# Causal attention on two 64-row tiles of TensorE, in pairs of heads, with 32-bit operands

**Trace summary.** One profiled execution on the slowest core, in us unless ns is written; L12 is line 12 of the kernel. 1 busy time (PEld: TensorE's weight loads), 2 busy tenths in 40 slices (PEclk: granted clock), 3 DMA queues, 4 the chain that ended last, 5 costly groups with the idle time before them and its releaser, 6 DMA issues.

```text
span 952.8 us, 21646 instructions
## 1 busy us (share of the span) xinstructions
PE 880.1 (92%) x6355; PEld 681.7 (72%) x6355; DVE 613.2 (64%) x1337; ACT 549.7 (58%) x1007; POOL 473.3 (50%) x723
## 2 busy tenths in 40 slices
PE   5988789999999999989897999999899999999993
PEld 5877344545544554459886888888799999999992
DVE  5888976877777877648745456444356656566552
ACT  4655166766766666778832333333267777777772
POOL 3445443444444544499005668311558178078751
PEclk9999899999999999999998999999999999999997
DMA  6778564535446256110001234101441432211420
GB/s 213 237 241 226 152 171 132 140 87 138 132 91 151 86 137 137 25 56 2 1 1 61 89 122 133 51 23 40 160 137 38 139 112 88 101 45 35 143 95 13
DMA packets 82158, 99.69 MB, mean 105 GB/s; under 512 B 12461, under 2 KB 77742, under 8 KB 81072
## 3 DMA queue, kind: packets, MB, share of 16 engines
q1 hardware_dynamic: 76048, 68.42, 26.4%
q0 software_dynamic: 6048, 30.45, 9.0%
HBM read 62.70 MB, written 36.51 MB: 104 GB/s over the span
## 4 chain that ended last, share of the span: by engine, by line
PE 73%; issue 8%; SPq 5%; DMA 5%; POOL 3%; DVE 3%; ACT 1%; POOLq 0%; DVEq 0%; ACTq 0%
PE ps L1341 15%; PE ps L1273 12%; PE ps L1211 7%; PE ps L1182 6%; PE ps L1197 6%; SPq L445 4%; DMA arena<-m_rows 3%; PE ps L1351 3%; PE ps L1352 3%; PE ps L1326 3%; POOL arena L551 3%; PE ps L1145 2%; PE ps L1354 2%; PE ps L1183 2%; PE ps L1297 2%
## 5 line engine op out<-in xcount | busy, mean ns | idle before, releaser
L913 DVE TENSOR_REDUCE negmax<-ps 128x1 f32<-128x384 f32 (+3 forms) x384 | 212.8, 598 | 66.8 <-PE ps L1183 66.1
L750 ACT ACTIVATE arena<-ps 128x512 f32<-128x512 f32 (+2 forms) x384 | 177.8, 530 | 71.8 <-PE ps L1197 70.1
L1182 PE MATMUL ps<-arena 96*128 96x384 bf16 (+3 forms) x512 | 142.8, 306 | 6.4 <-issue 5.1
L1197 PE MATMUL ps<-arena 99*128 99x256 bf16 (+3 forms) x512 | 132.2, 301 | 15.1 <-DMA arena<-m_rows 14.5
L1341 PE MATMUL ps<-w_split,xh 128*128 x456 | 125.6, 384 | 0.3 <-issue 0.3
L1273 PE MATMUL ps<-sx_hi,w_split 128*128 128x512 f32 x320 | 102.0, 401 | 9.3 <-DVE sx_lo L992 9.3
L1183 PE MATMUL ps<-mask_q,ident_bf 128*128 128x128 bf16 x512 | 104.3, 223 | 0.0
L1211 PE MATMUL ps<-arena 128*32 128x512 f32 (+3 forms) x1024 | 95.9, 446 | 1.3 <-POOL arena L608 1.3
L1341 PEld LDWEIGHTS ps<-w_split,xh 128*128 128x128 f32 x456 | 83.1, 190 | 13.1 <-issue 0.5
L1182 PEld LDWEIGHTS ps<-arena 96*128 96x128 bf16 x512 | 49.5, 98 | 50.1 <-DVE negmax L913 31.0
L606 POOL TENSOR_TENSOR idle<-zeros 128x1 f32<-128x1 f32 x128 | 24.7, 193 | 114.4 <-ACT arena L750 108.5
(11 more groups left out here) (183 smaller groups left out, 2163.1 us busy)
## 6 DMA issues: line engine op xcount, KB each, us to landing
arena<-qk_parts SPq DMA_DIRECT2D x384, 64.0 KB, 2.8
raw<-in_w_sets POOLq DMA_DIRECT2D x7, 2176.0 KB, 9.0
qk_parts<-arena SPq DMA_DIRECT2D x32, 384.0 KB, 2.6
arena<-in_x SPq DMA_DIRECT2D x16, 512.0 KB, 5.2
rows_rest<-template SPq DMA_DIRECT2D x8, 645.0 KB, 6.2
rows_in<-template SPq DMA_DIRECT2D x8, 640.0 KB, 3.4
arena<-rows_rest SPq DMA_DIRECT2D x38, 129.0 KB, 2.1
arena<-rows_in SPq DMA_DIRECT2D x38, 128.0 KB, 2.2
```

What stands on the lines that cost most here:

```text
L750: act.activation(probs[j][:, h:h + n], ps[:, 3 + t[1] % SLOTS, 0:n * w].rearrange("p (h n) -> p h n", h=n), ACT.Exp, scale=SCALE).then_inc ...
L913: v.tensor_reduce(nm[:, h:h + n, i:i + 1], ps[:, t[1] % SLOTS, 0:n * w].rearrange("p (h n) -> p h n", h=n), AX_X, ALU.max, negate=True).th ...
L1182: pe.matmul(dst, q_st[q][0:SR, h0 + a, i * P:w], k_st[q][0:SR, h0 + a, 0:w], start=True, stop=False)
L1197: mm = pe.matmul(ps[:, 3 + t[1] % SLOTS, a * w:(a + 1) * w], k_st[q][0:SM, h0 + a, j * P:(j + 1) * P], q_st[q][0:SM, h0 + a, j * P:S], sta ...
```

**Old kernel.**

| What | Before |
|---|---|
| Median of three runs | 957.87 us |
| The profiled execution's own time, its span | 954.57 us, 952.8 us |
| Busy: PE, DVE, ACT, POOL | 880.1, 613.2, 549.7, 473.3 us |
| Stretch 80 to 120 us: PE busy, granted clock | 30.34 of 40 us, 0.87 |
| Stretch 200 to 300 us: PE, DVE, ACT busy, granted clock | 97.50, 77.35, 68.59 of 100 us, 1.00 |
| Chain that ended last: PE; queue of the sync engine; DMA | 73%; 5%; 5% |

**Computes.**

```python
# x: (8, 512, 256); 16 heads of 16; 7 routed experts of 704, one shared
def attn(x):
    q, k, v = (split_heads(x @ w + b) for w, b in ((w_q, b_q), (w_k, b_k), (w_v, b_v)))
    scores = einsum('bhsd,bhtd->bhst', q, k) * 0.25
    scores = where(triu(ones(S, S), k=1), -inf, scores)
    out = einsum('bhst,bhtd->bhsd', softmax(scores), v)
    return merge_heads(out) @ w_o + b_o

x = layernorm(x + attn(x))
# ffn: a shared SwiGLU expert, and for each token the best of 7 (top 1 by sigmoid of the router)
x = layernorm(x + ffn(x))
```

**Patch.** Heads are taken in pairs, one on rows 0 to 63 of TensorE and one on rows 64 to 127. Each holds two 32-bit (fp32r) parts in 48 rows, and two rows of maxima. A unit now covers two banks of PSUM, so that a quad has six units in each pass instead of twelve; M and S units share three pairs of banks in rotation. The mask stays one bf16 matmul over all 128 rows for each head and block. VectorE and ScalarE work on both banks in one instruction. Loops over batch entries are written out. Each x tile is loaded once instead of twice, and the projection makes two parts with one operation each instead of three with four. The sync engine's order becomes: place the maxima of quad g, wait for the last S unit of quad g, load the stack of quad g+4 with eight DMAs instead of twelve, then place the maxima of quad g+1 with two DMAs instead of one.

```diff
-K_PARTS = (0, 0, 1, 1, 0, 2)
-Q_PARTS = (0, 1, 0, 1, 2, 0)
+NPART = 2
+SR = (NPART + 1) * DH
+SM = SR + NPART
+HALF = P // 2
...
+        M_UNITS = ((3, 0, 1), (3, 1, 1), (2, 0, 1), (2, 1, 1), (1, 0, 2), (0, 0, 2))
+        S_UNITS = ((0, 0, 1), (0, 1, 1), (1, 0, 1), (1, 1, 1), (2, 0, 2), (3, 0, 2))
+        S_LAG, M_TURN, V_LAG = 2 * U, U + 2, 2 * U - 2
+        def m_slot(s):
+            return 2 * (2 * s % 3)
+        def s_slot(s):
+            return 2 * ((2 * s + 1) % 3 if s < UNITS else 1 + s % 2)
...
+            def load_stack(g):
+                b, q = divmod(g, NQ)
+                wait(sp, scored, U * (g - NQ + 1))
+                for side, st in ((0, q_st[q]), (1, k_st[q])):
+                    for f in range(2):
+                        heads = slice(q * QH + f * PAIRS, q * QH + (f + 1) * PAIRS)
+                        both, to = qk_parts[side, b, heads], HALF * f
+                        sp.dma_start(st[to:to + NPART * DH].bitcast(F32), both.rearrange("h d t n -> (d t) h n")
                                      ).then_inc(stack_loaded[q], 16)
+                        sp.dma_start(st[to + NPART * DH:to + SR].bitcast(F32),
+                                     both[:, :, HIGH_AT[side]].rearrange("h d n -> d h n")
+                                     ).then_inc(stack_loaded[q], 16)
+            def place_max(g):
+                sp.wait_ge(m_copied, g + 1)
+                for f in range(2):
+                    to, n = HALF * f + SR, NPART * PAIRS * NT
+                    sp.dma_start(q_st[g % NQ][to:to + NPART].rearrange("p r n -> p (r n)").bitcast(F32),
+                                 m_rows[n * f:n * (f + 1)].bitcast(F32)
+                                 ).then_inc(m_placed, 16)
...
-            def stacks(b):
-                for q in range(NQ):
-                    if q < 2:
-                        load_stack(b, q + 2)
-                    elif not (isinstance(b, int) and b == B - 1):
-                        load_stack(b + 1, q - 2)
-                    place_max(b, q)
-                fill(b)
+            for g in range(QUADS):
+                if g % NQ == 0 and g:
+                    for m in range(4):
+                        sp.wait_ge(parts_stored[m], 16 * min(g // NQ + 2, B))
+                place_max(g)
+                if g + NQ < QUADS:
+                    load_stack(g + NQ)
+                if g % NQ == 2:
+                    fill(g // NQ)
...
+                    if unit(s - 2, S_LAG):
+                        pe.wait_ge(exped, s - 2 - S_LAG + 1)
+                    else:
+                        wait(pe, max_found, s - 2)
+                    for r in range(n):
+                        for f in range(2):
+                            rows = slice(HALF * f, HALF * f + SR)
+                            pe.matmul(ps[:, m_slot(s) + f, r * w:(r + 1) * w], q_st[q][rows, r0 + r, i * P:w],
+                                      k_st[q][rows, r0 + r, 0:w], start=True, stop=False)
+                        for f in range(2):
+                            mm = pe.matmul(ps[:, m_slot(s) + f, r * w + i * P:(r + 1) * w], sel[:, 0], above[:, 0],
+                                           start=False, stop=True)
                     mm.then_inc(max_scored, 1)
...
                     if u == 0:
+                        pe.wait_ge(m_placed, 32 * (g + 1))
+                    if s <= UNITS:
+                        pe.wait_ge(max_found, s)
+                    else:
+                        pe.wait_ge(exped, s - 2 - S_LAG + 1)
+                    for r in range(n):
+                        for f in range(2):
+                            rows = slice(HALF * f, HALF * f + SM)
+                            mm = pe.matmul(ps[:, s_slot(s) + f, r * w:(r + 1) * w], k_st[q][rows, r0 + r, j * P:(j + 1) * P],
+                                           q_st[q][rows, r0 + r, j * P:S], start=True, stop=True)
                     mm.then_inc(scored, 1)
```

More of the change, by code:

```diff
@@ L112, in block_kernel @@
         place[0] = 0
-        x_in = [carve(NT * D).rearrange("p (n c) -> p n c", n=NT) for _ in range(2)]
         xT_hi = [carve_r(f"xT_hi{i}", KD * S)[:].rearrange("p (k n) -> p k n", k=KD) for i in range(2)]
         xT_lo = [carve_r(f"xT_lo{i}", KD * S)[:].rearrange("p (k n) -> p k n", k=KD) for i in range(2)]
-        qk32 = [carve(S) for _ in range(AR)]
+        parts = [carve_r(f"parts{m}", NPART * S)[:].rearrange("p (t n) -> p t n", t=NPART) for m in range(4)]
         assert place[0] <= RAW
@@ L119, in block_kernel @@
         v_all = carve(B * NT * D).rearrange("p (b n c) -> p b n c", b=B, n=NT)
[L121 to L125, removed]
+        q_st = [carve_r(f"q_st{i}", PAIRS * S)[:].rearrange("p (r n) -> p r n", r=PAIRS) for i in range(NQ)]
+        k_st = [carve_r(f"k_st{i}", PAIRS * S)[:].rearrange("p (r n) -> p r n", r=PAIRS) for i in range(NQ)]
+        v_ext = [carve(QH * S // 4).rearrange("p (n h d) -> p n h d", n=NT, h=QH) for _ in range(2)]
         assert place[0] <= WORK
@@ L175, in block_kernel @@
         ident = sb("ident", [P, P])
-        ident_bf = sb("ident_bf", [P, P], BF16)
         zeros = sb("zeros", [P, P])
-        mask_q = sb("mask_q", [P, P], BF16)
+        tables = sb("tables", [P, 1, 2, P], BF16)
+        sel, above = (tables[:, :, i] for i in range(2))
         before = sb("before", [P, P], BF16)
@@ L223, in block_kernel @@
         pool_step = sem("pool_step")
-        x_loaded = [sem(f"x_loaded{i}") for i in range(2)]
+        x_loaded = [sem(f"x_loaded{b}") for b in range(B)]
         x_turned = sem("x_turned")
@@ L230, in block_kernel @@
         v_projected = sem("v_projected")
-        qk_read = sem("qk_read")
-        rest_made = sem("rest_made")
-        mid_made = sem("mid_made")
+        high_made = sem("high_made")
         low_made = sem("low_made")
         v_kept = sem("v_kept")
-        parts_stored = [sem(f"parts_stored{i}") for i in range(AR)]
-        x_again = [sem(f"x_again{i}") for i in range(2)]
+        parts_stored = [sem(f"parts_stored{i}") for i in range(4)]
         xb_made = sem("xb_made")
@@ L322, in block_kernel, with unit, quad_at @@
         h_banks = ps[:, 4:6].rearrange("p a n -> p (a n)")[:, 0:KI * P].rearrange("p (k n) -> p k n", k=KI)
-        qk_rows = QH * DH
-        qk_store = qk_parts.rearrange("w t r n -> w r t n")
         block = ctx.enter_context(nc.Block())
-        M_UNITS = [(i, h, n) for i in range(NT) for n in (2 if i < NT // 2 else 1,) for h in range(0, QH, n)]
-        S_UNITS = [(j, h, n) for j in range(NT) for n in (1 if j < NT // 2 else 2,) for h in range(0, QH, n)]
+        M_UNITS = ((3, 0, 1), (3, 1, 1), (2, 0, 1), (2, 1, 1), (1, 0, 2), (0, 0, 2))
+        S_UNITS = ((0, 0, 1), (0, 1, 1), (1, 0, 1), (1, 1, 1), (2, 0, 2), (3, 0, 2))
         U = len(M_UNITS)
[L335 to L350, removed]
+        UNITS = U * QUADS
+        S_LAG, M_TURN, V_LAG = 2 * U, U + 2, 2 * U - 2
+        S_DONE = {1: 0, 3: 1, 4: 2, 5: 3}
+        PV_STEPS = {S_LAG + 4: 0, S_LAG + 6: 1, S_LAG + 7: 2, S_LAG + 8: 3}
+        O_COPY, O_TURN, O_KEEP = S_LAG + 9, S_LAG + 10, S_LAG + 11
+        STEPS = UNITS + O_KEEP - U + 1
+        def m_slot(s):
+            return 2 * (2 * s % 3)
+        def s_slot(s):
+            return 2 * ((2 * s + 1) % 3 if s < UNITS else 1 + s % 2)
+        def unit(s, lag=0):
+            return divmod(s - lag, U) if 0 <= s - lag < UNITS else None
+        def quad_at(s, lag):
+            return (s - lag) // U if (s - lag) % U == 0 and 0 <= s - lag < UNITS else None
         LOW_LAG, PROJ_LAG, STD_LAG, NORM_LAG, X1_LAG, LOGIT_LAG = 1, 2, 3, 4, 5, 6
@@ L377, in tile_at, with batches @@
             return s - lag if 0 <= s - lag < RT else None
[L379 to L403, removed]
+        def batches(turn, project):
+            turn(0)
+            turn(1)
+            for b in range(B):
+                project(b)
+                if b + 2 < B:
+                    turn(b + 2)
@@ L406, in _, with rounds, load_x @@
+        FIRST_STEPS = (UNITS + 8, UNITS + 10, UNITS + 13, UNITS + 15, UNITS + 16, UNITS + 17)
+        assert len(FIRST_STEPS) <= LOGIT_LAG and FIRST_STEPS[2] > UNITS + S_LAG and FIRST_STEPS[-1] < STEPS
+        def rounds(body, residual=None):
+            for s in range(STEPS):
+                body(s)
+                if s in FIRST_STEPS and residual:
+                    tile_step(residual, FIRST_STEPS.index(s))
         @block.sync
         def _(sp):
+            def load_x(b):
+                sp.dma_start(xb[:, b * NT:(b + 1) * NT], x[b * NT:(b + 1) * NT].rearrange("n p c -> p n c")
+                             ).then_inc(x_loaded[b], 16)
+            load_x(0)
@@ L408, in _ @@
             sp.dma_start(wqkv, w_qkv.rearrange("p k n -> p (k n)")).then_inc(wqkv_in, 16)
[L411 to L425, removed]
@@ L430, in _ @@
                 sp.dma_start(dst, src).then_inc(consts_in, 16)
[L431 to L445, removed]
-                                     ).then_inc(stack_loaded[q], 16)
```

(156 more changed lines are left out.)

194 lines of the change are left out of this document (77 added, 117 removed).

**Estimate beforehand.** The prediction took TensorE, busy 97.5 of 100 us in attention, as the bound. Its sum was 958 - 54 (attention) - 10 (projection) + 151 (stall) + 28 (clock) = 1073 us, with a range of 1005 to 1140 us.

**Effect.** Run time went up by 40.2%.

The changed kernel takes 1345.6 us (median of four, 1331.9 to 1346.0), the kernel before 957.4 us in the same comparison: 1.402 times as long, 95% interval 1.393 to 1.412. The forecast was 1073 us with a range of 1005 to 1140, so the direction was right and the size was not.

What follows compares the result with a forecast made beforehand.

Steps and rivals of the forecast that it cites:

- the clock: In attention after each stall: some microseconds at half clock, put at 1.0 us a quad, 28 us, an estimate.
- the gain that did not come: In attention: halved score streaming and merged reductions and exponentials give 1.25 us a step, 262 us, a gain of 54 us.
- the stall: On the sync queue: placing behind the next load leaves TensorE idle 5.4 us before 28 of the quads, 151 us.
- the projection: Before attention: a lighter projection, without its last wait, gives some 10 us.
- The condition: In attention's score matmuls: what they stream is halved only if the two row tiles overlap; part of the 54 us gain.

**Why the direction was right and the size wrong.**

**Main cause.** The changed kernel takes 388 us more (1345.6 against 957.4 us), and two things make up nearly all of it. First, TensorE stands still before 28 of the 32 quads, because the placing of the next quad's maxima is queued behind a load that waits for this quad's last scores: 192.6 us of idle time, where it was 14.5 us. Second, the granted clock is at half speed through nearly all of attention (0.53 to 0.56 from 140 to 800 us, 0.99 to 1.00 before). Of attention's 717 us, 525 are not this wait; at the 10.0 us that a quad takes at full clock once the stall is gone, 32 quads would be 320 us. So the clock costs some 205 us. The account: +178 us of stall, +205 us of clock, +18 us because a quad needs more of TensorE than before even at full clock (320 against 316 - 14.5 us), -12 us in the projection, in all 389 us. The 205 and the 18 us are estimates, worked out from these numbers. Against the sum of the forecast the clock is 177 us more, the gain that did not come 72 us, the stall 27 us, and the projection 2 us less: 274 us of the 273 by which it was off.

**The stall was read rightly, and priced somewhat low.** The prediction took from the old trace that a load DMA holds the queue for 0.49 us, that a placing takes 3.4 us to the matmul, and that eight loads and two placings come between two quads: a chain of 6.7 us, of which a step of 1.3 us would be hidden, so 5.4 us of stall and 151 us in all. The trace has a chain of 7.27 us in the stall looked at, with only 0.5 us of it hidden, and 192.6 us over 28 quads, 6.9 us each: 178 us more than before. The old kernel with nothing but this order took 1249.2 us against 964.7, and the changed kernel with the placing put ahead of the load lost the wait but for 4.8 us.

**The clock was the term of the sum that was mis-sized: 28 us forecast, some 205 us measured.** The prediction put 1.0 us a quad on it, for some microseconds at half clock after each stall, as if the clock came back soon whatever TensorE did next. With the old score matmuls on 96 and 99 rows it does: in the old kernel with the stall added, the clock fell at each stall and was full again some 10 us later, 0.76 on the mean. With the new matmuls and the same kind of stall the mean is 0.53. Two runs show that few rows are enough for that. The old kernel with its score matmuls on 48 and 51 rows, no stall added and TensorE busy for 100 of 100 us, ran attention at 0.50 and took 1300.6 us against 965.3. The changed kernel without the stall, and with both heads of a pair on one 64-row tile, never waited either and had 0.57 in the middle of attention, with falls from full to half while TensorE was busy for 4 of 4 us. On two tiles and without the stall, the changed kernel took 977.7 to 1173.3 us in four executions, at mean clocks of 0.963 to 0.758; so its own pairs can hold the full clock, and do not always. The stalls see to it that the clock is lost: with the stalls kept but filled by matmuls over all 128 rows, it rose to 0.91 and the time fell to 1220.9 us, for more work. The Trainium skill, in "TensorE: Matmul & The Clock Gate", section "What's actually happening", ties the clock to how busy TensorE is. The trace with 48 rows disagrees: busy without a gap, at 0.50. The measurement decides.

**The gain of 54 us was not there.** The prediction halved what the score matmuls stream, "if the two row tiles overlap", took TensorE off the bound and put a step at 1.25 us, from the busy time of VectorE. At full clock a step takes 10.0 / 6 = 1.67 us, and TensorE is still the bound. The condition held; what failed is that the prediction put nothing on the price of going between row tiles and the whole array. With both heads on one tile a pair of 512 columns takes 0.66 us to its masks instead of 0.43, so the second tile's 512 columns, 0.21 us, are all but free. Pairs of 128, 256, 384 and 512 columns take 0.26, 0.31, 0.38 and 0.43 us: the columns once, at 2.4 GHz, and about 0.21 us fixed. The masks are dearer too: two take 0.21 us between matmuls on row tiles, and took 0.06 us each before. A pair of 512 columns with its masks is at 0.64 us, and two heads took 0.54 us before. Over a quad at full clock the score matmuls and masks take 6.4 us of TensorE, from start to start, where they took 6.1 us, though the columns streamed one after another fell from 10240 (4.3 us at 2.4 GHz) to 5120; the transposes of a quad take 0.3 us more as well. Eight pairs of bf16 matmuls of 256 columns, put into the same kernel one behind the other, took 0.79 us: there the fixed part is nearly gone. The Trainium skill, in "TensorE: Matmul & The Clock Gate", section "Part 3: Packing small matmuls", has matmuls on row tiles run concurrently. The trace agrees, by the bf16 pairs and by the fp32r pairs. "TensorEngine Tiling (Array Packing)", section "Key Properties", in the Trainium skill says that a change of tiling mode drains TensorE. The trace agrees in kind: a pair of 256 columns takes 0.31 us to its masks when it stands behind masks, and 0.21 us when it stands behind another pair. How much of the fixed part is drain and how much a weight load that nothing hides, no run took apart.

**The projection** was forecast 10 us lighter; attention begins at 90.27 instead of 102.26 us, 12 us.

**Left open.** Why the stall-free kernel keeps a full clock in one execution and has a lower mean in another was not found. Whether two tiles of 48 rows count for the clock as 96 rows was not tested by itself; the runs fit it, since the same matmuls kept on one tile had 0.53 to 0.57 in every 100 us of attention from 200 us on. That the clock would hold with the load placed right and the stacks on more rows was not tried.

**What to carry to other kernels.**

Before a transfer on the critical path is queued, look at what stands ahead of it in the same queue and what that waits for: here two calls in the wrong order put 6.9 us before 28 of 32 quads, and swapping them took it out. Read the busy share of TensorE together with its granted clock, and be ready for a rewrite whose matmuls use fewer rows, even at the same columns, to cost the clock as well. Count how often a kernel goes between row tiles and the whole array, and put a price on each time: here it was larger than the columns saved. And read what a matmul costs at several widths before saying that two of them do not overlap: at one width a fixed cost can look like a second stream.

**What the hardware did that was not expected.**

- Granted clock and rows: with bf16 score matmuls on 96 and 99 rows the middle of attention ran at 1.00, with 48 and 51 rows at 0.50, at the same columns and 97.5 and 100 us of 100 busy. Attention took 664 instead of 316 us.
- Row tiles with fp32r between full-height matmuls: pairs on rows 0 to 47 and 64 to 111 took 0.26, 0.31, 0.38 and 0.43 us for 128, 256, 384 and 512 columns. The second matmul is free, and the fixed 0.21 us takes the gain away. Eight pairs of 256 columns in bf16, one behind the other, took 0.10 us each.
- Work that computes nothing can save time: 56 matmuls in each of 28 stalls brought 125 us.
